# Choosing rows with the slots along the columns: two wide products, a clip and four one-column products

## What was changed

The half's result is laid out the other way round: blocks' counts on the partitions (122 of them: 120 counts, and two parts of the base), 512 slots along the columns. VectorE subtracts it from the slots' numbers and clips the difference, to between -1 and 0 for the counts and not at all for the base; four products with one column (`weigh`) sum over the partitions and lay the sums on the slots' partitions, and VectorE adds a constant and writes the index. The sums lie in unused columns of banks 4 and 5 (bank 7 for expert 7), and some waits move with them. The order on both engines is interleaved anew: the index of a half is written after the next half is clipped.

```diff
@@ -108,7 +108,9 @@
         "group": group,
         "other_group": (group - 1) * 3e38,
         "first_of_expert": (p[:, None] == np.arange(E)[None, :]),
-        "slot_numbers": p[:, None] + P * np.arange(SLOT_TILES)[None, :],
+        "slots_back": L + (P + 1) * (p[:, None] + P * np.arange(SLOT_TILES)[None, :]),
+        "least": np.where(p < L, -1.0, -2.0 * CAP)[:, None],
+        "most": np.where(p < L, 0.0, 2.0 * CAP)[:, None],
         "base_high": base // P,
         "base_low": base % P,
         "trials": np.tile(trials, (P, 1)),
@@ -137,6 +139,7 @@
         "ones": np.ones((P, P)),
         "steps": same - in_front,
         "wrap": -last_to_first,
+        "weigh": np.where(p < L, 1.0, np.where(p == L, -P, -1.0))[:, None] * np.array([1.0, 0.0]),
     }
     at, n = {}, 0
     for name, a in parts.items():
@@ -321,9 +324,7 @@
         counts = sb("counts", [P, 4])
         normed = xn_all[:, :, :].rearrange("p a b -> p (a b)")[
             :, normed_at:normed_at + 2 * SLOT_TILES * D].rearrange("p (s m d) -> p s m d", s=2, m=SLOT_TILES)
-        marked = take("xin", 4 * L).rearrange("p (a b) -> p a b", b=L)
-        place = sb("place", [P, 3, 4])
-        base2 = sb("base2", [P, 4, 2])
+        marked = take("xin", 4 * P).bitcast(F16).rearrange("p (q n) -> p q n", q=2)[0:L + 2]
         index = sb("index", [P, E * SLOT_TILES], I32)
 
         fstats = take("xn", SLOT_TILES * 6).rearrange("p (m n) -> p m n", m=SLOT_TILES)
@@ -336,6 +337,10 @@
         def rank_bank(e, q):
 
             return 6 if q and e < E - 1 else 7
+
+        def places(e, q):
+
+            return banks[:, 5 - q if e < E - 1 else 7, 384 + 4 * e:388 + 4 * e]
 
         def logit_bank(c):
 
@@ -432,6 +437,8 @@
         onehot_ready = sem("onehot_ready")
         row_ready = sem("row_ready")
         row_used = sem("row_used")
+        marked_ready = sem("marked_ready")
+        place_ready = sem("place_ready")
         index_ready = sem("index_ready")
         rank_ready = sem("rank_ready")
         base_ready = sem("base_ready")
@@ -1116,12 +1123,23 @@
                     pe.wait_ge(steps_ready, e // 2 + 1)
                 if e:
                     pe.wait_ge(row_used, 2 * e + q - (0 if q and e == E - 1 else 1))
+                if q and e == E - 1:
+                    pe.wait_ge(index_ready, 2 * e + q)
+                for part in range(2):
+                    mm = pe.matmul(banks[0:L + 2, rank_bank(e, q), :], steps[:, 2 * e + part, :],
+                                   onehot[:, e % 2, part, 4 * q * P:4 * (q + 1) * P],
+                                   start=part == 0, stop=part == 1)
+                mm.then_inc(row_ready, 1)
+
+            def place(e, q):
+
+                pe.wait_ge(marked_ready, 2 * e + q + 1)
+                if 0 < e < E - 1:
+                    pe.wait_ge(index_ready, 2 * e + q - 1)
                 for m in range(4):
-                    for part in range(2):
-                        mm = pe.matmul(banks[:, rank_bank(e, q), m * (L + 2):(m + 1) * (L + 2)],
-                                       onehot[:, e % 2, part, (4 * q + m) * P:(4 * q + m + 1) * P],
-                                       steps[:, 2 * e + part, :], start=part == 0, stop=part == 1)
-                mm.then_inc(row_ready, 1)
+                    mm = pe.matmul(places(e, q)[:, m:m + 1], marked[:, q, m * P:(m + 1) * P],
+                                   half["weigh"][0:L + 2, 0:1], start=True, stop=True)
+                mm.then_inc(place_ready, 1)
 
             def ffn_turn(n):
 
@@ -1144,14 +1162,14 @@
                         ffn_turn(n + 1)
                     if n:
                         pe.wait_ge(gelu_ready, FC * (n - 1) + f + 1)
+                    elif f == FC - 1:
+                        pe.wait_ge(index_ready, 2 * E - 2)
                     pe.matmul(banks[:, 1 + f, :], w1_ring[:, e % 2, f * P:(f + 1) * P], xt_all[:, g],
                               start=True, stop=True).then_inc(up_ready, 1)
 
             def down(n):
 
                 e, g = n // 2, n % 2
-                if n == 1:
-                    pe.wait_ge(row_used, 2 * E - 2)
                 pe.wait_ge(gelu_ready, FC * (n + 1))
                 if n > 1:
                     pe.wait_ge(down_copied, n - 1)
@@ -1167,6 +1185,7 @@
                     pe.matmul(banks[:, 4, 0:P], cut["group"], peaks, start=True, stop=True).then_inc(peak_spread, 1)
                 if pair == 3:
                     pe.wait_ge(sum_ready, 1)
+                    pe.wait_ge(index_ready, 2 * E - 4)
                     pe.matmul(banks[:, 4, P:P + 1], cut["group"], sc[:, 4:5], start=True, stop=True).then_inc(sum_spread, 1)
                     pe.wait_ge(spread_in_ready, 2)
                     pe.matmul(banks[:, 4, 2 * P:2 * P + 2 * E], cut["ones"],
@@ -1175,17 +1194,28 @@
                     ffn_turn(0)
                 offsets(pair)
                 differences(pair)
-                for e in (2 * pair, 2 * pair + 1):
-                    if e < E - 1:
-                        for q in range(2):
-                            ranks(e, q)
+                ranks(2 * pair, 0)
+                ranks(2 * pair, 1)
+                place(2 * pair, 0)
+                if pair < PAIRS - 1:
+                    ranks(2 * pair + 1, 0)
+                    place(2 * pair, 1)
+                    ranks(2 * pair + 1, 1)
+                    place(2 * pair + 1, 0)
+                    place(2 * pair + 1, 1)
+                else:
+                    place(2 * pair, 1)
             for e in range(E):
                 up(2 * e)
                 if e == 0:
                     ranks(E - 1, 0)
                 up(2 * e + 1)
+                if e == 2:
+                    place(E - 1, 0)
                 if e == 3:
                     ranks(E - 1, 1)
+                if e == 4:
+                    place(E - 1, 1)
                 down(2 * e)
                 if e < E - 1:
                     ffn_turn(2 * e + 2)
@@ -1493,6 +1523,7 @@
             def nearest_of_partitions():
 
                 dve.tensor_reduce(sc[:, 0:1], far, AX.X, ALU.min).then_inc(dve_own, own.one())
+                number(3, 1)
                 dve.wait_ge(dve_own, own.all())
                 dve.tensor_scalar(peaks, cut["identity"], sc[:, 0:1], -1.0, ALU.mult, ALU.mult).then_inc(peak_ready, 1)
 
@@ -1580,6 +1611,8 @@
                 for kind, compare in enumerate((ALU.is_lt, ALU.is_equal)):
                     dve.tensor_tensor(both(marked_off[:, pair, kind]), both(gone[:, cols]), cutoff, compare
                                       ).then_inc(dve_own, own.one())
+                if pair == 1:
+                    number(1, 1)
                 dve.wait_ge(dve_own, own.all())
                 dve.tensor_tensor_scan(flat(numbered[:, pair]), keep[:, :, :].rearrange("p a b -> p (a b)"),
                                        flat(marked_off[:, pair]), 0.0, ALU.mult, ALU.add).then_inc(totals_ready, 1)
@@ -1613,24 +1646,20 @@
                 for e in (2 * pair, 2 * pair + 1):
                     mark(e)
 
-            def choose(e, halves=(0, 1)):
-
-                for q in halves:
-                    dve.wait_ge(row_ready, 2 * e + q + 1)
-                    rows = banks[:, rank_bank(e, q), 0:4 * (L + 2)].rearrange("p (m t) -> p m t", m=4)
-
-                    dve.tensor_tensor(marked[:, :, :], rows[:, :, 0:L],
-                                      cut["slot_numbers"][:, 4 * q:4 * q + 4].unsqueeze(2).broadcast_to([P, 4, L]),
-                                      ALU.is_le).then_inc(dve_own, own.one())
-                    dve.tensor_copy(base2[:, :, :], rows[:, :, L:L + 2]).then_inc(row_used, 1)
-                    dve.wait_ge(dve_own, own.all())
-                    dve.wait_ge(row_used, 2 * e + q + 1)
-                    dve.tensor_reduce(place[:, 0, :], marked[:, :, :], AX.X, ALU.add).then_inc(dve_own, own.one())
-                    dve.scalar_tensor_tensor(place[:, 1, :], base2[:, :, 0], float(P), base2[:, :, 1],
-                                             ALU.mult, ALU.add).then_inc(dve_own, own.one())
-                    dve.wait_ge(dve_own, own.all())
-                    dve.tensor_tensor(index[:, e * SLOT_TILES + 4 * q:e * SLOT_TILES + 4 * q + 4], place[:, 0, :],
-                                      place[:, 1, :], ALU.add).then_inc(index_ready, 1)
+            def choose(e, q):
+
+                dve.wait_ge(row_ready, 2 * e + q + 1)
+                dve.tensor_tensor(marked[:, q, :], half["slots"][0:L + 2, 4 * q * P:4 * (q + 1) * P],
+                                  banks[0:L + 2, rank_bank(e, q), :], ALU.subtract).then_inc(row_used, 1)
+                dve.wait_ge(row_used, 2 * e + q + 1)
+                dve.tensor_scalar(marked[:, q, :], marked[:, q, :], cut["least"][0:L + 2], cut["most"][0:L + 2],
+                                  ALU.max, ALU.min).then_inc(marked_ready, 1)
+
+            def number(e, q):
+
+                dve.wait_ge(place_ready, 2 * e + q + 1)
```

(28 more changed lines are left out.)

## What the kernel has to compute

```python
frames = x.reshape(x.shape[:-1] + (n_frames, HOP))       # 32 x 938 frames of 128 samples
h = einsum('bfh,kh->bfk', frames, DCT)
h = h + long_convolution(layernorm(h))
x_flat = layernorm(h).reshape(N, 128)
probs = softmax(x_flat @ Wr, axis=0)                     # 8 experts, over all rows
vals, idx = top_k(probs.T, 1024)                         # 1024 rows of each expert
selected = x_flat[idx]
out_e = gelu(selected @ W1 + b1) @ W2 + b2
out = h + zeros.at[idx].add(vals * out_e)
```

## Baseline

| | before |
|---|---|
| median of 3 executions | 597.65 us (594.77 to 598.14) |
| the profiled execution | 594.67 us, its span 592.9 us |
| PE / DVE / ACT / POOL busy over the span | 70% / 68% / 49% / 51% |
| 340 to 370 us: PE, DVE, POOL busy; granted clock | 10.21, 24.74, 13.38 us; 0.50 |
| 390 to 400 us: PE, DVE, POOL busy; granted clock | 0.00, 0.62, 7.56 us; 0.50 |
| 460 to 500 us: PE, DVE, POOL busy; granted clock | 37.08, 30.09, 30.23 us; 1.00 |
| 500 to 593 us: PE, DVE, POOL busy; granted clock | 59.04, 35.19, 66.69 us; 0.83 |

### Profiler output for the unedited kernel

How to read it: one execution, slowest core, us unless ns; L and a number is a source line. 1 busy time by engine, 2 the same in 40 slices (tenths; PEclk the granted TensorE clock), 3 DMA queues, 4 the chain that set the end, 5 groups by cost and what they waited for, 6 DMA issues and landing times.

```text
span 592.9 us, 12156 instructions
## 1 busy us (share of the span) xinstructions
PE 417.0 (70%) x4006; PEld 332.9 (56%) x4006; DVE 405.5 (68%) x1614; ACT 292.1 (49%) x560; POOL 300.1 (51%) x213
## 2 busy tenths in 40 slices
PE   6898888999888888899434433200399989996910
PEld 5786788966777788865222222100266657775700
DVE  4877977799588977799565588812877768746100
ACT  2787840066699740067655500110278668685400
POOL 0467840048587740058000017774536688788774
PEclk9999999999999999999555555555599999997965
DMA  8679607599978316699899801111102345453322
GB/s 166 134 194 279 145 14 162 127 250 258 209 155 144 70 27 154 164 293 264 256 381 314 275 4 44 49 51 31 34 27 77 64 71 77 72 70 37 32 27 22
DMA packets 86117, 77.45 MB, mean 131 GB/s; under 512 B 15022, under 2 KB 82930, under 8 KB 85810
## 3 DMA queue, kind: packets, MB, share of 16 engines
q1 hardware_dynamic: 68674, 64.52, 41.7%
q0 software_dynamic: 10368, 8.40, 9.9%
q10 hardware_dynamic: 7024, 3.89, 2.8%
HBM read 52.27 MB, written 39.39 MB: 155 GB/s over the span
## 4 chain that ended last, share of the span: by engine, by line
PE 34%; DVE 18%; issue 16%; POOL 12%; DMA 10%; ACT 6%; another core or an unknown queue 2%; SPq 1%; ACTq 1%; DVEq 0%; POOLq 0%
POOL out L1851 9%; PE banks L1007 7%; PE banks L1034 5%; PE banks L933 4%; DMA xin<-in_x 4%; PE banks L1044 3%; PE banks L1077 3%; PE banks L1147 3%; PE banks L1160 2%; ACT xn L684 2%; DMA ring<-toeplitz 2%; PE banks L919 2%; DVE xn L1527 2%; DVE place L1628 1%
## 5 line engine op out<-in xcount | busy, mean ns | idle before, releaser
L1837 POOL DMA_INDIRECT hid<-kept,index x64 | 66.3, 1036 | 103.6 <-DVE index L1632 85.0
L1228 DVE BATCH_NORM_STATS2 stats<-hid 120x6 f32<-120x128 f32 (+1 forms) x512 | 104.9, 278 | 16.8 <-ACT hid L675 16.4
L1851 POOL DMA_INDIRECT out<-hid,index x56 | 88.9, 1587 | 26.0 <-issue 15.8
L933 PE MATMUL banks<-const,xt 128*120 128x128 f32 x512 | 72.7, 287 | 11.3 <-ACT xt L670 10.8
L779 ACT ACTIVATE xt<-banks 128x480 f32<-128x480 f32 x64 | 36.3, 571 | 86.4 <-PE banks L1034 85.2
L933 PEld LDWEIGHTS banks<-const,xt 128*120 128x120 f32 x512 | 62.8, 189 | 19.8 <-ACT xt L670 13.7
L1759 POOL TENSOR_TENSOR small<-small,powers 120x16 f32<-120x16 f32 (+2 forms) x18 | 47.9, 2661 | 43.9 <-DVE small L1246 43.9
L1827 POOL TENSOR_TENSOR small<-small,powers 120x16 f32<-120x16 f32 x15 | 43.2, 2900 | 42.2 <-DVE small L1246 36.9
L1007 PE MATMUL banks<-xn,ring 122*120 122x128 f32 x512 | 59.3, 276 | 7.2 <-DMA xn<-s 3.0
L1160 PEld LDWEIGHTS banks<-w_ring,xn 128*128 128x128 f32 x512 | 60.5, 196 | 4.5 <-issue 4.5
L1007 PEld LDWEIGHTS banks<-xn,ring 122*120 122x120 f32 x512 | 57.7, 189 | 8.7 <-issue 7.6
(11 more groups left out here) (220 smaller groups left out, 697.1 us busy)
## 6 DMA issues: line engine op xcount, KB each, us to landing
kept<-out SPq DMA_DIRECT2D x1, 15008.0 KB, 51.4
xin<-in_x SPq DMA_DIRECT2D x28, 480.0 KB, 6.8
out<-hid SPq DMA_DIRECT2D x14, 960.0 KB, 11.1
w_ring<-in_L_ffn_W SPq DMA_DIRECT2D x16, 256.0 KB
ring<-toeplitz SPq DMA_DIRECT2D x32, 112.5 KB
toeplitz<-ring SPq DMA_DIRECT2D x6, 545.0 KB, 10.6
out<-hid SPq DMA_DIRECT2D x2, 784.0 KB
xin<-in_x SPq DMA_DIRECT2D x4, 384.0 KB
```

The lines of the kernel that those rows point to most:

```text
L933: mm = pe.matmul(banks[0:L, 2 + n % 4, i * D:(i + 1) * D], xt[:, n % 2, i, :], cut["basis_t"], start=True, stop=True)
L1228: ins = dve.bn_stats(stats[:, slot, b, :], hid[:, bass.ds(c * HB + b, 1), :].rearrange("p a k -> p (a k)"))
L1837: pool.indirect_dma_start(found[:, n, :], None, kept, bass.IndirectOffsetOnAxis(ap=index[:, n:n + 1], axis=0)).then_inc(found_in[e], 16)
L1851: pool.indirect_dma_start(rows, at_rows, adds[:, n, :], None, compute_op=ALU.add, oob_is_err=True, bounds_check=ROWS * FRAMES - 1).then_in ...
```

## A guess before measuring

VectorE was taken to set the halves' pace, TensorE after the change: 5 us saved, about 1 us given back, net 4 us, plus 2 us from idle stretches. Forecast 591.5 us, range 577 to 600 us.

## On the chip

About level: a run takes 0.4% less time than it did.

| | median | lowest to highest | executions |
|---|---|---|---|
| before | 596.43 us | 593.93 to 599.17 | 20 |
| changed | 593.17 us | 589.48 to 597.09 | 20 |

The medians lie 3.3 us apart, where 6.1 us were forecast. The ratio is 0.996, 95% interval 0.9942 to 0.9979, which stands for 2.4 us (1.3 to 3.5). Measured once more, the changed kernel had a ratio of 0.992 (0.9894 to 0.9947). The profiled execution of the changed kernel took 594.22 us, its span is 592.4 us.

The account below looks back on a forecast made before the run.

Parts of the forecast that it names:

- A half saves 0.3 to 0.4 us, as TensorE takes over the pace: In the halves of experts, VectorE falls from 1.66 to some 1.05 us; TensorE, at 1.3 to 1.4 us, sets the pace.
- Fourteen halves lie ahead of the expert stage, worth 5 us: Ahead of the expert stage, fourteen halves each save about 0.35 us, 5 us in all.
- The start of the expert stage gives back about 1 us: At the last expert's start, TensorE must wait for the clipped half before the feed-forward products, losing about 1 us.
- The two idle stretches of 13.06 and 10.13 us may shrink: Between the halves and GpSimd's adds, gaps resembling late instructions could shrink, move or grow with shorter programs; 2 us gain counted.
- What the adds' start gains, the end gains: GpSimd's indirect adds, 1.87 us apart, run almost without a gap from 463.68 us, so an earlier start carries to the end.
- The rival, one more idle stretch of 10 us: Strongest way to the slower side: another 10.13 us idle stretch, giving 603.7 us; slower by over 0.5% had chance 0.16.

## Looking back

### Why the prediction was right or wrong

What happened: the medians fell by 3.3 us (596.43 to 593.17 us), and the ratio, 0.996 with an interval of 0.9942 to 0.9979, stands for 2.4 us, where 591.5 us, 6.1 us less, were forecast. The direction was right; the size was off by half or more. The main cause of the gain is that VectorE's work for half an expert went from 1.66 to about 1.2 us: the eight halves between the first and the third scan save 3.1 us (32.6 to 29.5 us, equal within 0.1 us in the three traces without the change and in the six with it and no added clips), and 7.1 us of clips added in these halves made the kernel 7.0 to 8.0 us slower. The main cause why no more arrived lies in the stretch behind, in which VectorE and TensorE stand or creep while GpSimd issues its gathers: six further halves should have saved 2.3 us there, and from the third scan to the first add to the output it took 72.6 us in place of 70.2 us (means of two traces). With the gathers held back for a while in both kernels, the same change was worth 6.7 us.

*A half saves 0.3 to 0.4 us, as TensorE takes over the pace.* Right: 0.39 us. The working gave less than it was said to give, since TensorE's 1.3 to 1.4 us leave 0.26 to 0.36 us of 1.66 us, and its parts were off against each other. The clip was put at 0.24 us as half of a comparison over 1,024 columns and takes 0.41 to 0.57 us, so that VectorE needs 1.2 us and not 1.05 us. The four one-column products were bounded by 0.5 us and take 0.27 us, so that TensorE needs 1.2 us too.

*Fourteen halves lie ahead of the expert stage, worth 5 us.* Right only where nothing else holds the engines. With the gathers held back from the 25th on, the changed kernel was 6.7 us faster than the old one held in the same way (599.81 against 606.54 us), 5.2 us of it at the first add.

*The start of the expert stage gives back about 1 us.* Mis-sized. From the last scan to the first feed-forward product it took 9.72 us against 7.81 us with the gathers held, 1.9 us more. The clock seems to add to that: in the first trace the granted clock was 0.53 over 430 to 432 us and 1.00 over 432 to 434 us in the old kernel (1.2 and 2.4 GHz), but 0.50 over 430 to 434 us and 0.92 over 434 to 436 us in the changed one; TensorE had been busy with sixteen short products just before the first feed-forward product in the one, and had waited for clipped halves in the other. From the first product to the first add it took 17.3 us in the old kernel and 18.2 us in the changed one. With two feed-forward products set ahead of the one-column products of that expert, the first add came 100.0 us after the first extraction in one trace and 103.1 us in the other, where the changed kernel has 103.4 us; so what this start is worth stays open.

*The two idle stretches of 13.06 and 10.13 us may shrink, which was counted as 2 us of gain.* This is the step that failed. They were taken for something of the program's length, and they are not: they go with GpSimd's unbroken row of gathers. With the gathers held back, VectorE had no gap over 1.1 us for 25 us. When they ran again, the stretch lay in other code: VectorE was idle for 34.46 us, 29 us of them with its input ready, and TensorE began only one product in 1.4 to 2.8 us from 421 to 448 us. So a shorter program could not shorten these stretches, and no 2 us were gained. Six halves at 0.39 us, less the 1.9 us given back, should have left 0.4 us of gain between the third scan and the first add; measured is a loss of 2.4 us.

Why it took longer is only in part known. The change made the indices come sooner, so GpSimd did not run dry after 40 gathers as before but went on for 48 in one trace and 54 in the other, and the engines stayed slow until it stopped. With the same kernel made to stop at 40, the first add came 3.4 us earlier (99.9 against 103.2 and 103.5 us after the first extraction), and the kernel took 589.29 us, ratio 0.9911 (0.9872 to 0.9951). That interval meets the changed kernel's, so the total does not bear this out, and the traces are single ones: two of the kernel before differ by 0.9 us in that stretch, and two of the kernel with two early feed-forward products by 3.1 us, and the faster of those had an unbroken row of 48 gathers. That the gathers cause the idle stretches is shown; that the longer row cost the 2.4 us is not.

*What the adds' start gains, the end gains.* Not quite. The first add comes only 0.7 us earlier counted from the first scan, yet the end comes 2.3 us earlier (means of two traces each): from the first add to the end the changed traces take 145.1 and 144.6 us, the old ones 146.2 and 146.7 us. So 1.6 us of the gain in these traces lie behind the first add, where nothing was to get cheaper. An add takes 1,571 ns in place of 1,587 ns in the mean, which is 0.9 us over 56. Why is not known. In the kernel stopped at 40 the stretch took 146.5 us, so it is no fixed part of the change, and of the 3.4 us that its first add came earlier only 1.9 us were left at the end.

The rival, one more idle stretch of 10 us, did not come. The gaps were broken up and prolonged instead.

One reading of the gaps is late instructions, and the traces speak against it. Between 384 and 432 us the kernel before has instruction packets only at 401 to 403 us, while its first gap runs from 386.3 to 399.4 us. In the changed kernel with the gathers held from the 25th on, no instruction packet moves from 410 to 459 us, so the standstill of VectorE from 421 to 450 us and TensorE's slow stretch began and ended without one. The Trainium skill, page "Runtime: NRT & Kernel Launch", section "Instruction fetch mechanics", says that a sequencer fetches its next block of instructions by a DMA queue of its own while it executes the current one, at a cost that is mostly hidden; nothing in these stretches is at odds with that. By what path the gathers hold the engines was not tried.

### What to carry to other kernels

When work is taken from an engine that feeds another, ask what the fed engine will do with the earlier start, and whether that slows the first. An idle stretch that no engine of the kernel ends should be laid beside what the others were doing in it: holding that activity back for once shows in one run whether it goes along. And judge the change by marks near it, since the work in front of it varied here by more than the change was worth.

### What the runs showed of the hardware

While GpSimd issued indirect gathers of 128 rows, most of them 1.25 us apart, the other engines became slow, at a DMA share of only 0.16 to 0.2. VectorE stood with its input ready for 13 us (386.4 to 399.4 us, kernel before) and for 29 us (421.4 to 450.5 us, changed kernel with the gathers held from the 25th on), or did one short instruction in 1.4 us (401.67 and 403.08 us, changed kernel). In that 29 us stretch TensorE began one product in 1.4 to 2.8 us, and ScalarE stood with its input ready for 23.7 us. At other times an engine went on beside the gathers: in the second trace of the changed kernel ScalarE took up a product 9.6 us late while TensorE made six in 5.5 us (from 415.57 us). When the row ended they went on 1 to 5 us later.

It took a while to set in: 32 to 38 us after the first gather, so that the first 22 to 27 gathers did no harm (in the kernel before VectorE was busy for 21.69 of the 26 us from 360 to 386 us), and after a pause of 12 to 25 us again 10 to 14 us behind the next gather. The indirect adds, 1.86 us apart, did not do it: from 460 to 500 us TensorE was busy for 37.08 of 40 us beside them, at a DMA share of 0.46 (kernel before).

A clip over 512 half-precision columns in place took VectorE 0.41 us or more where one comparison over 1,024 columns into another tile took 0.478 us: between these two, half the columns saved little.
